# Performer attention heads: VectorE makes the low parts in place of GpSimd, and the query squares are folded to 64 sums

**Profile.** The page is one execution under the profiler, slowest core; times in us unless marked ns, Lnnn a source line. Parts: engine busy times, 40 slices in busy tenths (PEclk is TensorE's granted clock), DMA queues, the critical chain, the costliest instruction groups (busy, mean ns, idle before and its releaser), DMA issues.

```text
span 693.1 us, 12935 instructions
## 1 busy us (share of the span) xinstructions
PE 666.2 (96%) x4794; PEld 643.8 (93%) x4794; DVE 471.0 (68%) x990; ACT 379.6 (55%) x648; POOL 219.3 (32%) x202
## 2 busy tenths in 40 slices
PE   8999999599999999899999999999999999999996
PEld 8999999598899998799999999999999889988996
DVE  7999999999566564866556566465455533758663
ACT  7967775775346557366555565465403241365451
POOL 1013030011043336235474466364403033133320
PEclk9999999799989999999999999999999999999998
DMA  4000002000173200201021010111006200032101
GB/s 133 27 1 1 1 2 74 0 2 2 29 212 96 76 18 1 69 31 39 30 67 40 30 53 31 52 38 45 0 5 196 89 9 1 1 117 66 46 0 38
DMA packets 32268, 30.66 MB, mean 44 GB/s; under 512 B 5058, under 2 KB 30329, under 8 KB 32228
## 3 DMA queue, kind: packets, MB, share of 16 engines
q1 hardware_dynamic: 32227, 30.13, 14.4%
HBM read 29.47 MB, written 0.65 MB: 43 GB/s over the span
## 4 chain that ended last, share of the span: by engine, by line
PE 49%; issue 9%; DVE 6%; POOL 4%; ACT 3%; DMA 1%; POOLq 0%; DVEq 0%; ACTq 0%
PE g_fm L137 16%; PE g_rt L137 13%; PE g_fm L1439 4%; PE g_rt L2224 4%; PE g_rt L1454 3%; PE g_fm L2199 3%; POOL ffn_w_lo L116 2%; POOL g_w_lo L116 2%; PE g_fm L1850 1%; DVE heads_k_sum L1660 1%; PE g_aux L1866 1%; PE g_aux L1075 1%; DVE heads_kvo_hi L1730 1%; DMA ffn_raw<-in_L_ffn_W 1%; DVE layer_att L1745 1%
## 5 line engine op out<-in xcount | busy, mean ns | idle before, releaser
L798 PE MATMUL g_fm<-count_src_space,count_dst_space 125*125 125x313 bf16 x640 | 107.7, 297 | 0.5 <-DVE count_src_space L494 0.4
L116 DVE TENSOR_TENSOR ffn_hid_lo<-ffn_hid,ffn_hid_hi 128x628 fp32r<-128x628 f32 x56 | 51.3, 920 | 56.7 <-ACT ffn_hid L1367 56.7
L798 PEld LDWEIGHTS g_fm<-count_src_space,count_dst_space 125*125 125x125 bf16 x640 | 85.7, 136 | 1.6 <-DVE count_src_space L494 1.0
L491 DVE TENSOR_SCALAR count_dst_space<-count_node_no,count_dst_f 125x626 bf16<-125x626 f16 x160 | 54.4, 377 | 0.1
L798 PE MATMUL g_rt<-count_src_space,count_dst_space 125*125 125x313 bf16 x160 | 47.6, 297 | 0.0
L1367 ACT ACTIVATE ffn_hid_hi<-g_fm,g_affine 128x628 fp32r<-128x628 f32 x32 | 28.0, 875 | 32.1 <-PE g_fm L1439 28.4
L116 POOL TENSOR_TENSOR ffn_w_lo<-ffn_raw,ffn_w_hi 128x512 fp32r<-128x512 f32 x19 | 25.8, 1363 | 52.1 <-DVE ffn_w_hi L1196 52.1
L677 ACT ACTIVATE count_src_space<-count_away,count_field,count_neg_field 125x314 bf16<-125x314 f16 x70 | 39.2, 637 | 0.0
L116 POOL TENSOR_TENSOR heads_kT_lo<-heads_kT,heads_kT_hi 128x628 fp32r<-128x628 f32 x14 | 21.7, 1547 | 51.0 <-ACT heads_kT L1772 51.0
L116 POOL TENSOR_TENSOR g_w_lo<-first_head_raw,g_w_hi 128x512 fp32r<-128x512 f32 x18 | 25.4, 1412 | 36.7 <-ACT g_w_hi L1764 34.5
L188 POOL TENSOR_TENSOR g_rstd<-g_mv,g_minus_half 125x1 f32<-125x1 f32 x12 | 7.7, 646 | 88.3 <-DVE g_mv L181 88.3
(11 more groups left out here) (463 smaller groups left out, 1990.9 us busy)
## 6 DMA issues: line engine op xcount, KB each, us to landing
first_w<-in_L_ffn_expert_w SPq DMA_DIRECT2D x9, 256.0 KB, 4.4
ffn_raw<-in_L_ffn_expert_w SPq DMA_DIRECT2D x9, 256.0 KB, 2.8
first_w<-in_L_ffn_W SPq DMA_DIRECT2D x8, 256.0 KB, 3.1
ffn_raw<-in_L_ffn_W SPq DMA_DIRECT2D x8, 256.0 KB, 3.8
first_head_raw<-in_L_mix_Wk SPq DMA_DIRECT2D x8, 256.0 KB, 2.7
first_head_raw<-in_L_mix_Wq SPq DMA_DIRECT2D x8, 256.0 KB, 2.7
first_head_raw<-in_L_mix_Wv SPq DMA_DIRECT2D x8, 256.0 KB
first_head_raw<-in_L_mix_Wo SPq DMA_DIRECT2D x8, 256.0 KB, 3.3
```

Source lines behind the costliest of these rows:

```text
L116: return engine.tensor_tensor(lo[at], whole[at], hi[at].bitcast(F32), ALU.subtract)
L491: ins = nc.vector.tensor_scalar(hot_dst[:, i, :], node_no[:], dst_f[:, c:c + 1], None, ALU.is_equal)
L798: mm = nc.tensor.matmul(cnt[t][0:R, 0:LO], hot_dst[:, i, t * R:(t + 1) * R], hot_src[:, i, 0:LO], start=first, stop=last)
```

**Old kernel.**

- median of 3 runs: 692.12 us
- the profiled execution's own time: 695.09 us
- its span: 693.1 us
- TensorE matmul busy: 666.2 us, 96%
- VectorE busy: 471.0 us, 68%
- ScalarE busy: 379.6 us, 55%
- GpSimd busy: 219.3 us, 32%

**Reference program.**

```python
def _phi(x, proj):
    u = jnp.einsum('bshd,md->bshm', x, proj)
    sq = 0.5 * jnp.sum(jnp.square(x), axis=-1, keepdims=True)
    return jnp.exp(u - sq) * (1.0 / np.sqrt(M)) + EPS_ATT
scale = KD ** (-0.25)
q = (jnp.einsum('bsd,dhk->bshk', inputs, Wq) + bq) * scale
k = (jnp.einsum('bsd,dhk->bshk', inputs, Wk) + bk) * scale
v = jnp.einsum('bsd,dhk->bshk', inputs, Wv) + bv
phi_q = _phi(q, proj)
phi_k = _phi(k, proj)
kv = jnp.einsum('bshm,bshk->bhmk', phi_k, v)
z = jnp.einsum('bshm,bhm->bsh', phi_q, phi_k.sum(axis=1))
attn = jnp.einsum('bshm,bhmk->bshk', phi_q, kv) / z[..., None]
attn_out = jnp.einsum('bshk,hkd->bsd', attn, Wo) + bo
```

**Change tried.** VectorE makes the low parts of all four weights, of queries and keys, and of the adjacency tile, and subtracts the first row of the value weights (`shift_head_values`); GpSimd keeps only its fills of constants in the heads. The sum of the query squares, 128 partitions, is folded to 64, and the high part of the 64 sums goes to partitions 0 to 63 of one tile and the low part to 64 to 127. One pair of matmuls then adds both. On VectorE the first operation of the query features moves ahead of the kvT copies, and the key bias ahead of the query sum.

```diff
@@ -1014,11 +1014,11 @@
         sp.dma_start(g.bv_row[:], inp["L1_mix_bv"][bass.ds(h, 1)]).then_inc(g.head_w_in[m], 16)
 
 
-def shift_head_values(pool_eng, nc, g, h):
-
-    pool_eng.wait_ge(g.head_w_in[WV], h * 48 + 48)
+def shift_head_values(eng, ops, g, h):
+
+    eng.wait_ge(g.head_w_in[WV], h * 48 + 48)
     raw = g.head_raw[WV]
-    nc.gpsimd.tensor_tensor(raw[:], raw[:], g.wv_first[:].unsqueeze(1).to_broadcast(list(raw.shape)), ALU.subtract).then_inc(g.wv_shifted, 1)
+    ops.tensor_tensor(raw[:], raw[:], g.wv_first[:].unsqueeze(1).to_broadcast(list(raw.shape)), ALU.subtract).then_inc(g.wv_shifted, 1)
 
 
 def bias_head_values(act, nc, g, h):
@@ -1175,7 +1175,7 @@
                 for t in range(T):
                     at = slice(t * R, (t + 1) * R)
                     nc.gpsimd.tensor_tensor(g.edges[:, t, at], g.edges[:, t, at], g.ident[0:R, 0:R], ALU.add)
-                shift_head_values(pool_eng, nc, g, 0)
+                shift_head_values(pool_eng, nc.gpsimd, g, 0)
                 for m in (WV, WO, WK, WQ):
                     pool_eng.wait_ge(g.head_w_hi[m], 1)
                     rest(nc.gpsimd, head_wgt[m], g.head_raw[m]).then_inc(g.head_w_lo[m], 1)
@@ -1549,6 +1549,7 @@
     ROW = D + 2
     UQ, K0, Q0 = 4, 6, 8
     Z0 = 2 * T
+    HALF = P // 2
     with ExitStack() as ctx:
         a = Scope(nc, ctx, "heads")
         raw, proj, hb, bo = g.head_raw, g.proj, g.hb, g.bo
@@ -1562,7 +1563,8 @@
         qT, kT = a.sb("qT", [P, KB, NF]), a.sb("kT", [P, KB, NF])
         qT_parts, kT_parts = a.parts("qT", [P, KB, NF]), a.parts("kT", [P, KB, NF])
         q_sq, k_sq = a.sb("q_sq", [P, KB, NF]), a.sb("k_sq", [P, KB, NF])
-        q_sum, k_sum, q_sum_parts = a.sb("q_sum", [P, NF]), a.sb("k_sum", [P, NF]), a.parts("q_sum", [P, NF])
+        q_sum, k_sum, q_sum_split = a.sb("q_sum", [P, NF]), a.sb("k_sum", [P, NF]), a.sb("q_sum_split", [P, NF], F32R)
+        q_half = a.sb("q_half", [HALF, NF])
 
         exp_k, exp_q = g.xn, g.xT
         phi_q, phi_k = a.parts("phi_q", [P, KB, NF]), a.parts("phi_k", [R, T, KD])
@@ -1615,41 +1617,6 @@
             for part in range(2):
                 nc.gpsimd.memset(kvo[part][:, :, D + 1:ROW].bitcast(F32), 0.0).then_inc(consts, 1)
 
-            def shift_values(h):
-
-                shift_head_values(pool_eng, nc, g, h)
-
-            def weights_low(h, m):
-                pool_eng.wait_ge(w_hi[m], h + 1)
-                rest(nc.gpsimd, wgt[m], raw[m]).then_inc(w_lo[m], 1)
-
-            def qk_low(h, what, f):
-
-                pool_eng.wait_ge(fm_free, h * 6 + (2 * what + f + 1))
-                parts, whole = ((kT_parts, kT), (qT_parts, qT))[what]
-                rest(nc.gpsimd, parts, whole, (slice(None), f)).then_inc(qk_lo, 1)
-
-            def next_head(h, with_adjacency=False):
-                weights_low(h, WK)
-                weights_low(h, WQ)
-                shift_values(h)
-                if with_adjacency:
-                    pool_eng.wait_ge(adj_hi, h)
-                    rest(nc.gpsimd, g.adj, g.edges, (slice(None), bass.ds(h - 1, 1))).then_inc(adj_lo, 1)
-                qk_low(h, 0, 0)
-                qk_low(h, 0, 1)
-                weights_low(h, WV)
-                weights_low(h, WO)
-                qk_low(h, 1, 0)
-                qk_low(h, 1, 1)
-
-            with pool_eng.Fori(0, T) as h:
-                next_head(h + 1, with_adjacency=True)
-            with pool_eng.Fori(T, H - 1) as h:
-                next_head(h + 1)
-            weights_low(H, WK)
-            weights_low(H, WQ)
-
         @block.vector
         def _(dve):
             own = Own(dve, vec)
@@ -1660,9 +1627,11 @@
                 nc.vector.tensor_tensor(to[:], sq[:, 0], sq[:, 1], ALU.add).then_inc(summed, 1)
                 if what:
                     dve.wait_ge(summed, h * 2 + 2)
-                    nc.vector.tensor_copy(q_sum_parts[0][:], q_sum[:]).then_inc(q_sum_ready, 1)
-                    dve.wait_ge(q_sum_ready, h * 2 + 1)
-                    rest(nc.vector, q_sum_parts, q_sum).then_inc(q_sum_ready, 1)
+                    nc.vector.tensor_tensor(q_half[:], q_sum[0:HALF], q_sum[HALF:P], ALU.add).then_inc(q_sum_ready, 1)
+                    dve.wait_ge(q_sum_ready, h * 3 + 1)
+                    nc.vector.tensor_copy(q_sum_split[0:HALF], q_half[:]).then_inc(q_sum_ready, 1)
+                    dve.wait_ge(q_sum_ready, h * 3 + 2)
+                    nc.vector.tensor_tensor(q_sum_split[HALF:P], q_half[:], q_sum_split[0:HALF].bitcast(F32), ALU.subtract).then_inc(q_sum_ready, 1)
 
             def key_bias(h):
                 dve.wait_ge(aux_done, h * 2 + 1)
@@ -1686,6 +1655,21 @@
             first_qk_low(1, 1)
             sum_squares(0, 1)
 
+            def weights_low(h, m):
+                dve.wait_ge(w_hi[m], h + 1)
+                rest(nc.vector, wgt[m], raw[m]).then_inc(w_lo[m], 1)
+
+            def low_part(h, what, f):
+
+                dve.wait_ge(fm_free, h * 6 + (2 * what + f + 1))
+                parts, whole = ((kT_parts, kT), (qT_parts, qT))[what]
+                rest(nc.vector, parts, whole, (slice(None), f)).then_inc(qk_lo, 1)
+
+            def adjacency_low(t):
+
+                dve.wait_ge(adj_hi, t + 1)
+                rest(nc.vector, g.adj, g.edges, (slice(None), bass.ds(t, 1))).then_inc(adj_lo, 1)
+
             def adjacency(t):
 
                 dve.wait_ge(dinv_in, 16)
@@ -1697,15 +1681,21 @@
                 nc.vector.tensor_tensor(halves(g.xT_parts[1][:, f]), fm[f][:, :, 0:CH], halves(g.xT_parts[0][:, f].bitcast(F32)), ALU.subtract)
 
             def head(h, last=False, with_adjacency=False):
+                weights_low(h + 1, WK)
                 dve.wait_ge(uk_exp, h + 1)
                 nc.vector.tensor_single_scalar(phi_k[0][:], exp_k[:], EPS, ALU.add).then_inc(pk_ready, 1)
                 dve.wait_ge(pk_ready, h * 2 + 1)
                 nc.vector.scalar_tensor_tensor(phi_k[1][:], exp_k[:], EPS, phi_k[0][:].bitcast(F32), ALU.add, ALU.subtract).then_inc(pk_ready, 1)
+                if not last:
+                    shift_head_values(dve, nc.vector, g, h + 1)
+                weights_low(h + 1, WQ)
                 if with_adjacency:
                     adjacency(h)
                 dve.wait_ge(px_hi, h + 1)
                 nc.vector.tensor_tensor(pxT[1][:].rearrange("p k m -> p (k m)"), rt[0][:],
                                         pxT[0][:].rearrange("p k m -> p (k m)").bitcast(F32), ALU.subtract).then_inc(px_lo, 1)
+                if with_adjacency:
+                    adjacency_low(h)
 
                 dve.wait_ge(aux_done, h * 2 + 2)
                 z = aux[:, Z0:Z0 + 2 * KB].rearrange("p (k a) -> p k a", k=KB)[:, :, 0]
@@ -1717,21 +1707,25 @@
                     own.settle()
                     rest(nc.vector, g.xn_parts, feature0, (slice(None), slice(None), slice(0, 1))).then_inc(restored, 1)
 
+                dve.wait_ge(fm_free, h * 6 + (UQ + 2))
+                nc.vector.tensor_single_scalar(phi_q[0][:], exp_q[:], EPS, ALU.add).then_inc(pq_ready, 1)
                 dve.wait_ge(kvt_done, h + 1)
                 whole = rt[1][:].rearrange("p (k m) -> p k m", k=KB)
                 nc.vector.tensor_copy(kvT[0][:], whole).then_inc(kvt_hi, 1)
                 dve.wait_ge(kvt_hi, h + 1)
                 rest(nc.vector, kvT, whole).then_inc(kvt_lo, 1)
-                dve.wait_ge(fm_free, h * 6 + (UQ + 2))
-                nc.vector.tensor_single_scalar(phi_q[0][:], exp_q[:], EPS, ALU.add).then_inc(pq_ready, 1)
                 dve.wait_ge(pq_ready, h * 2 + 1)
                 nc.vector.scalar_tensor_tensor(phi_q[1][:], exp_q[:], EPS, phi_q[0][:].bitcast(F32), ALU.add, ALU.subtract).then_inc(pq_ready, 1)
+                if not last:
+                    weights_low(h + 1, WV)
+                    low_part(h + 1, 0, 0)
                 dve.wait_ge(kvo_done, h + 1)
                 nc.vector.tensor_copy(kvo[0][:, :, 0:D], rt[2][:].rearrange("p (k m) -> p k m", k=KB)).then_inc(kvo_hi, 1)
                 dve.wait_ge(kvo_hi, h + 1)
                 nc.vector.tensor_tensor(kvo[1][:, :, 0:D], rt[2][:].rearrange("p (k m) -> p k m", k=KB),
                                         kvo[0][:, :, 0:D].bitcast(F32), ALU.subtract).then_inc(kvo_lo, 1)
                 if not last:
+                    low_part(h + 1, 0, 1)
                     sum_squares(h + 1, 0)
                 else:
                     for f in (1, 0):
@@ -1744,8 +1738,11 @@
                     dve.wait_ge(out_free, h * T + (t + 1))
                     nc.vector.scalar_tensor_tensor(g.att[:, t], bank[0:R, 0:D], rec[:, t:t + 1], g.att[:, t], ALU.mult, ALU.add).then_inc(out_free, 1)
                 if not last:
+                    weights_low(h + 1, WO)
+                    low_part(h + 1, 1, 0)
+                    key_bias(h + 1)
                     sum_squares(h + 1, 1)
-                    key_bias(h + 1)
+                    low_part(h + 1, 1, 1)
 
             with dve.Fori(0, T) as h:
```

(7 more changed lines are left out.)

**Predicted.** The prediction took TensorE to bound the eight heads, about 27 us each. From 692.1 us it took 4.7 for matmuls and 2.6 for the att-tile wait, and added 2.4 for new waits: 687.2 us, range 685.0 to 690.5.

**Outcome.** Change in run time: -0.65%.

The kernel after takes 688.19 us, median of 6 runs (687.11 to 689.8), beside 692.35 us for the kernel before in the same series. The ratio is 0.9935, 95% interval 0.9918 to 0.9951: 4.2 us faster. The profiled execution took 688.27 us, with a span of 686.5 us.

The account below looks back on a forecast made before the run.

Parts of the forecast that it names:

- The query-sum matmuls: On TensorE, one pair of query-sum matmuls fewer per feature block, two blocks in eight heads: 16 x 0.29 = 4.7 us saved.
- third term: The 2.4 us added in the sum for TensorE newly waiting on VectorE's chain, mainly before the key features.
- The hold-up by GpSimd: TensorE's wait for the att tiles, 2.6 us in all, goes as the key sum drops from 2.07 to 0.8 us.
- The new wait: TensorE waits 0.1 to 0.4 us at the high key features, more in adjacency-tile heads: 2 to 2.5 us in all.
- The wait expected in the heads with an adjacency tile: A new wait of 0.1 to 0.2 us in those heads, where ScalarE's copy comes later.
- Fits in 27 us: VectorE gains some 8 us of work per head beside its 15 and still fits into 27, but in program order.

**Why the forecast of the time held, and where its steps did not.**

The main cause of the gain is that GpSimd no longer holds up VectorE's operations. With the low parts moved to VectorE and the query sums left as they were, the kernel took 688.88 us, 3.2 us less than the 692.12 before; the full change, with the fold as well, came to 688.19, 4.2 us less than the 692.35 of its own series. The runs of these two kernels overlap, so what the fold adds to the move is read below from the stages of the profiled executions alone. With the fold alone, GpSimd still making the low parts, the kernel took 697.16 us, 5.0 us more than before.

**The time.** The forecast was 687.2 us in a range of 685.0 to 690.5, faster. 688.19 us lies inside, and the gain of 4.2 us is near the 4.9 of the forecast. In part that is luck: two of the three terms of the sum were too small, and they have opposite signs.

**The query-sum matmuls** were put at 4.7 us saved. The size on TensorE was right: 0.29 us twice per head, 16 x 0.29 = 4.6 us. The fold also adds an operation to VectorE's chain ahead of the key features, which the forecast counted in its third term, and there most of the saving goes again. By the profiles of the full change and of the move alone, the fold is worth beside a quiet GpSimd 1.0 us in the first seven heads (187.1 to 186.2 us) and 0.3 in the last. Without the move it costs, as the 697.16 us show.

**The hold-up by GpSimd** was put at 2.6 us, from one listed wait, for the att tiles, behind a key sum of 2.07 us. The mechanism was right, the term too small. The key sum fell to 0.81 us, the output stage of a head from 4.05 to 3.64 us, some 3.0 us over seven heads. The key products also ran late in each head before, on the low part of the key features, and moving the low parts alone brought that stage from 3.74 to 3.57 us in the fourth head; over eight heads that is 1.5 us more (0.37 of it in the first), 4.5 in all. There the high key features took 0.83 us instead of the 1.16 they took beside a GpSimd operation, and began 0.12 us sooner after the head's start: VectorE copies the key bias ahead of the query sum, so ScalarE's exponentials end sooner. How the 0.17 us divide between the two was not measured.

That GpSimd does this under VectorE's new order too was shown by giving it one useless subtract per head in the kernel after: a 0.81 us operation of VectorE took 1.21, and the output stage went from 3.64 to 3.92 us, 1.9 us over seven heads. In the kernel before the two records stand so:

```profile
400.37 1.54 POOL L116 TENSOR_TENSOR heads_kT_lo<-heads_kT,heads_kT_hi 128x628 fp32r<-128x628 f32 x1 [0.48 <-ACT heads_kT L1772]
...
400.52 2.05 DVE L1660 TENSOR_TENSOR heads_k_sum<-heads_k_sq 128x628 f32<-128x628 f32 x1
```

GpSimd's operation began first and had 1.39 us left; the sum took 1.24 us longer than its own 0.81. The Trainium skill, "SBUF — State Buffer", section "Who interferes with whom", says that the two engines share a pair of ports as an exclusive lock: whoever issues first has it for the whole instruction, and a VectorE instruction with two SBUF inputs contends with a GpSimd instruction that reads SBUF. The traces agree: extra time appears where a GpSimd record began first, and VectorE loses what is left of that record less some 0.14 us. With 1.39, 1.37, 1.12, 0.54 and 0.47 us left it lost 1.24, 1.23, 0.98, 0.40 and 0.34 us (the key sum before, the cast and the subtract with the fold alone, the key low part beside the useless subtract, the high key features before). The key sum, the subtract and the key low part have two SBUF inputs; the cast and the high key features have one, and lost time by the same measure.

**The new wait** was put at 2 to 2.5 us, 2.4 in the sum, mostly at the high part of the key features. This was the step that failed. In the times of the kernel before, the forecast let the high part start near 385.1 us; the operations that it counts ahead of it, 3.89 + 0.66 us from 380.3, add up to only 384.85, and so the part would end 0.2 us before TensorE wants it at 385.86. In the fourth head it did end 0.2 us early. The low part behind it was left out. It takes VectorE 1.49 us, while TensorE needs 1.18 us for its two groups with the high part. So it ended 0.16 us after TensorE wanted it and lengthened the key products from 3.74 to 3.88 us, and from the unhindered 3.57 by 0.3. Against before that is 1.0 us over eight heads, against the move alone 2.5. In the first head alone the high part was late, by 0.78 us, which the forecast didn't have. Together the wait is 3.3 us where there was none with the move alone, in place of 2.4. The wait expected in the heads with an adjacency tile, behind ScalarE's copy, did not show: the stage behind it takes 0.36 us in both kernels.

The cause is VectorE's program order: with the key weights' low part behind the key features instead of ahead, the wait for the low features fell from 2.1 to 0.3 us, and the eight heads of the trace became 1.3 us shorter. That kernel took 685.93 us, 2.3 us less by the medians, with runs that overlap those of the kernel after.

**Fits in 27 us.** This step held. VectorE was busy for 16.5 us of the fourth head before and for 22.5 of it after: 6.0 us more, less than the 8 of the forecast, since its operations got shorter at the same time. TensorE waits for it almost only at the key features.

**What stays open.** With the terms as measured the sum is -4.6 - 4.5 + 3.3 = -5.8 us, and the eight heads in the trace are 5.7 us shorter, but the medians moved by 4.2 and the two profiled executions lie 6.8 us apart (695.09 and 688.27). The rest of the program, whose code is the same, took between 498.3 and 501.7 us in the six profiled executions (span less the first seven heads), with the granted clock of the whole run between 0.981 and 0.989. Such a scatter is as large as the difference; what of it belongs to the change was not settled.

**What to carry to other kernels.**

An operation on one engine whose record is longer than that of the same shape elsewhere in the same trace (2.07 beside 0.81 us) points at another engine's operation that began before it; look for that overlap before counting its time as work. Moving GpSimd's elementwise work on SBUF to VectorE can add much less busy time to VectorE than it takes from GpSimd (42 us beside 108 here), and shorten what TensorE waits for. When an engine's chain feeds another in two parts, place both: here the second part came late, because it takes 1.49 us to make and the first only 1.18 us to use up. Do not judge two parts of a change one by one when both act on the same in-order chain: here the one part alone gained 3.2 us, the other alone lost 5.0, and both together gained 4.2, which the runs do not tell apart from the 3.2.

**What the runs showed of the hardware that was not expected.**

A VectorE cast with a single SBUF input (64 x 628 to fp32r) is held up by GpSimd as well: 1.71 us with a GpSimd subtract under way, 0.48 without. VectorE operations of 128 x 512 that read PSUM kept their 0.69 us, also where a GpSimd record was under way: in the kernel before, the kvO high part ran from 399.19 us beside a GpSimd subtract from 398.34 to 399.88. An add over 64 partitions takes as long as one over 128, 809 and 814 ns for 628 columns, so folding partitions saves VectorE nothing; what it saves is a pass of TensorE. GpSimd is held up in turn: its query low part took 2.18 us in the kernel before and 1.83 with the fold alone, where a VectorE operation on SBUF had begun just before it, and 1.55 where none had. It too lost what was left of the other record less some 0.14 us: 0.64 of 0.78 and 0.29 of 0.43.
